# Output projection of two cross attentions: its tiles moved into the last loop steps, its bias added in pieces

## The edit

In both cross attentions the separate projection stage is gone. `project_out(t)` stands in the tensor program behind `turn(n)` of the last steps: in the first attention tile 0 at step 29, tile 1 at step 30, tiles 2 and 3 at step 31; in the second tile 0 at step 30, tiles 1 and 2 at step 31. The other tiles follow the last step's values, each waiting only for the two batches that its rows come from. The 7 filler products are removed. VectorE's adds are placed among its own last steps, and the late ones behind the last `move_o`. GpSimd adds the bias to one tile in each of the batches 5 to 12. The arithmetic is the same.

```diff
@@ -738,6 +738,14 @@
     high0, w0 = use * (B + 2), use * 2
     KV_BANK, O_BANK, TURN_BANK = 4, 5, 6
 
+
+    OUT_EARLY = {30: [0], 31: [1, 2]} if ahead else {29: [0], 30: [1], 31: [2, 3]}
+    OUT_BANKS = [4, 0, 1, 2, 3, 4, 0, 1] if ahead else [4, 4, 0, 1, 2, 3, 4, 0]
+    OUT_BIAS = range(5, 5 + TT)
+    OUT_LATE = range(OUT_EARLY[31][-1] + 1, TT)
+    out_done, bias_added = c.sem("out_done"), c.sem("bias_added")
+    following = c.norms.get(norm_use + 1)
+
     MAX_BANKS = ((0, 1), (1, 2), (2, 4))
 
     def sync(sp):
@@ -837,6 +845,19 @@
                                     v_tok[b % 2][:, t, chunk * P + 32 * i:chunk * P + 32 * i + 32],
                                     probs_t[:, t, i * P:(i + 1) * P], start=(t == 0), stop=(t == KT - 1))
             ins.then_inc(pv_done, 1)
+
+        def project_out(t):
+
+            pe.wait_ge(o_moved, b0 + 2 * t + 2)
+            if t == 0:
+                pe.wait_ge(kv_moved, kv0 + per * B)
+            if OUT_BANKS[t] in OUT_BANKS[:t]:
+                before = max(u for u in range(t) if OUT_BANKS[u] == OUT_BANKS[t])
+                pe.wait_ge(x_ready, TT * norm_use + before + 1)
+            for k in range(DC):
+                ins = pe.matmul(c.psum[:, OUT_BANKS[t], 0:D], c.o_feat[:, k, t * P:(t + 1) * P], wo[:, k, :],
+                                start=(k == 0), stop=(k == DC - 1))
+            ins.then_inc(out_done, 1)
 
         def turn_inverse(n):
             chunk = n % DC
@@ -868,9 +889,12 @@
                 project_v(b + 1, range(KT))
             elif not ahead and chunk and b + 2 < B:
                 project_k(b + 2)
+            for t in OUT_EARLY.get(n, ()):
+                project_out(t)
         values(steps - 1)
         turn_inverse(steps - 1)
-        keep_busy(c, pe, TURN_BANK, 7)
+        for t in OUT_LATE:
+            project_out(t)
 
     def scalar(act):
         weights.wait(act)
@@ -963,6 +987,15 @@
                 ins = dve.tensor_tensor(c.o_feat[:, :, at], own[:, :, 0, :], own[:, :, 1, :], ALU.add)
             ins.then_inc(o_moved, 1)
 
+        def add_out(t):
+            if t == 0:
+                dve.wait_ge(bias_added, out_use + 1)
+            dve.wait_ge(out_done, TT * out_use + t + 1)
+            dve.tensor_tensor(c.x_tok[:, t, :], c.psum[:, OUT_BANKS[t], 0:D], c.x_tok[:, t, :], ALU.add)\
+               .then_inc(x_ready, 1)
+            if following:
+                following.follow(dve, t)
+
         if not ahead:
             move_k(0)
         move_v(0)
@@ -971,9 +1004,15 @@
             move_k(1)
         for n in range(steps):
             b, chunk = divmod(n, DC)
+            if n == steps - 1:
+                for t in OUT_EARLY[n - 1]:
+                    add_out(t)
             invert(n)
             if n + 1 < steps:
                 max_rows(n + 1)
+            if n == steps - 2:
+                for t in OUT_EARLY.get(n - 1, ()):
+                    add_out(t)
             move_turned(n)
             if chunk == 0 and b:
                 move_o(b - 1)
@@ -983,7 +1022,11 @@
                 move_v(b + 1)
             elif not ahead and chunk and b + 2 < B:
                 move_k(b + 2)
+        for t in OUT_EARLY[steps - 1]:
+            add_out(t)
         move_o(B - 1)
+        for t in OUT_LATE:
+            add_out(t)
 
     def gpsimd(pool):
         def split_high(raw, parts):
@@ -1034,6 +1077,8 @@
         context_high(1)
         context_low(1)
         diagonal(1)
+
+        pool.wait_ge(c.sem("xn_ready"), TT * (norm_use + 1))
         for b in range(B):
             if b + 2 < B:
                 context_high(b + 2)
@@ -1044,10 +1089,14 @@
             widen(2 * b + 1)
             if beside:
                 beside.round(pool, b)
+            if b in OUT_BIAS:
+                t = b - OUT_BIAS[0]
+                ins = pool.tensor_tensor(c.x_tok[:, t, :], c.x_tok[:, t, :], bo[:], ALU.add)
+                if b == OUT_BIAS[-1]:
+                    ins.then_inc(bias_added, 1)
 
     s.sync, s.tensor, s.scalar, s.vector, s.gpsimd = sync, tensor, scalar, vector, gpsimd
-    out = out_projection(c, norm_use, out_use, c.o_feat, DC, wo, weights, [(o_moved, B * (use + 1))], bo)
-    return [s, out]
+    return [s]
```

## The program it belongs to

```python
x = x + xattn(layernorm(x), ctx_1024, mask, L0_xattn_*)     # 16 heads of 16
x = x + self_attention(layernorm(x), L0_attn_*)
x = x + quantized_ffn(layernorm(x), L0_ffn_*)
x = x + xattn(layernorm(x), ctx_1024, mask, L1_xattn_*)
x = x + self_attention_gated(layernorm(x), L1_attn_*)
x = x + experts_ffn(layernorm(x), L1_ffn_*)

def xattn(q_in, kv, mask, Wq, Wk, Wv, Wo, bo):
    q, k, v = q_in @ Wq, kv @ Wk, kv @ Wv                   # cut into 16 heads
    p = softmax(where(mask, q @ k.T / 4, -inf))
    return (p @ v).reshape(B, 64, 256) @ Wo + bo
```

## Where the time went without the edit

| what | value |
|---|---|
| time, 3 runs | 833.84 us (833.3 to 834.37) |
| profiled execution | 832.08 us, span 830.3 us |
| TensorE busy | 738.7 us (89%) |
| VectorE busy | 546.9 us (66%) |
| ScalarE busy | 382.2 us (46%) |
| GpSimd busy | 268.6 us (32%) |
| mean granted TensorE clock | 0.972 of full speed |
| line 352, output projections, share of the chain that ended last | 5% (all four of them) |
| bias pass at line 342 in the first cross attention | 4.53 us, from 151.42 |
| statistics operation of one tile (line 201) | 0.42 us |
| add of one tile (line 360) | 0.42 us |
| one o_feat write: line 963 / line 960, medians | 0.291 us / 0.281 us |
| last add ends, first / second cross attention | 163.84 / 559.90 us |

### Its profile

One profiled execution on the slowest core, in us unless ns is written; L12 is line 12 of the kernel. 1 busy time (PEld: TensorE's weight loads), 2 busy tenths in 40 slices (PEclk: granted clock), 3 DMA queues, 4 the chain that ended last, 5 costly groups with the idle time before them and its releaser, 6 DMA issues.

```text
span 830.3 us, 19413 instructions
## 1 busy us (share of the span) xinstructions
PE 738.7 (89%) x7664; PEld 541.5 (65%) x7666; DVE 546.9 (66%) x1242; ACT 382.2 (46%) x993; POOL 268.6 (32%) x318
## 2 busy tenths in 40 slices
PE   6899999799999997999679999989988869878997
PEld 3688888557777786857537666764454454636876
DVE  5578777634655544799657888868479842348677
ACT  1467766222433321276536777722356532322453
POOL 3656675362111600030125555421123103300351
PEclk9999999999999999999999999999979988979999
DMA  4411122021000210013001111600000000000011
GB/s 162 140 41 40 29 79 76 6 63 42 24 24 24 80 47 6 12 52 124 17 19 47 39 40 40 213 1 0 1 2 2 2 2 0 21 1 1 24 34 51
DMA packets 26049, 33.73 MB, mean 41 GB/s; under 512 B 3809, under 2 KB 17265, under 8 KB 25970
## 3 DMA queue, kind: packets, MB, share of 16 engines
q1 hardware_dynamic: 25970, 32.63, 12.7%
HBM read 31.55 MB, written 1.05 MB: 39 GB/s over the span
## 4 chain that ended last, share of the span: by engine, by line
PE 57%; DVE 21%; ACT 13%; issue 4%; DMA 2%; POOL 2%; SPq 0%; DVEq 0%; ACTq 0%; POOLq 0%
ACT L1p L893 7%; PE psum L1229 5%; PE psum L352 5%; PE psum L72 5%; PE psum L73 4%; PE psum L74 4%; PE psum L1200 3%; PE psum L823 3%; PE psum L1861 3%; PE psum L813 2%; PE psum L1759 2%; PE psum L836 2%; PE psum L1214 2%; PE psum L1255 2%; DVE L1nm L927 1%
## 5 line engine op out<-in xcount | busy, mean ns | idle before, releaser
L893 ACT ACTIVATE L0p<-psum,L0nm 128x256 f32<-128x256 f32 x128 | 59.0, 473 | 41.5 <-DVE L0nm L927 41.5
L893 ACT ACTIVATE L1p<-psum,L1nm 128x256 f32<-128x256 f32 x128 | 59.0, 473 | 32.9 <-DVE L1nm L927 32.9
L927 DVE TENSOR_REDUCE L1nm<-psum 128x1 f32<-128x256 f32 (+1 forms) x96 | 42.9, 502 | 6.7 <-PE psum L813 6.6
L1395 DVE TENSOR_REDUCE a_nm<-psum 128x8 f32<-128x512 f32 x16 | 11.0, 686 | 53.3 <-PE psum L1263 53.3
L927 DVE TENSOR_REDUCE L0nm<-psum 128x1 f32<-128x256 f32 (+1 forms) x96 | 42.9, 502 | 1.4 <-PE psum L813 1.4
L80 PE MATMUL psum<-ones_bf,identity_bf 128*128 128x512 bf16 x118 | 29.6, 405 | 7.5 <-POOL identity_bf L165 7.5
L2441 DVE SCALAR_TENSOR_TENSOR x_tok<-psum,m_prob,x_tok 128x256 f32<-128x256 f32 x64 | 26.9, 474 | 13.2 <-PE psum L74 13.2
L823 PE MATMUL psum<-identity,L1p 128*128 128x128 f32 x256 | 34.1, 277 | 0.0
L1229 PEld LDWEIGHTS psum<-ahead_ctx,a_xp 128*128 128x128 f32 x256 | 29.2, 192 | 6.3 <-issue 3.2
L823 PE MATMUL psum<-identity,L0p 128*128 128x128 f32 x256 | 33.2, 273 | 0.0
L1154 POOL TENSOR_TENSOR a_w_high<-ahead_ctx,ones 128x512 fp32r<-128x512 f32 x7 | 9.1, 1294 | 73.9 <-DMA ahead_ctx<-in_L_attn_pos 73.9
(11 more groups left out here) (334 smaller groups left out, 2273.6 us busy)
## 6 DMA issues: line engine op xcount, KB each, us to landing
L0ctx<-in_ctx SPq DMA_DIRECT2D x16, 256.0 KB, 2.7
ahead_ctx<-in_ctx SPq DMA_DIRECT2D x16, 256.0 KB, 2.6
L1ctx<-in_ctx SPq DMA_DIRECT2D x16, 256.0 KB, 2.6
ahead_ctx<-in_L_attn_w SPq DMA_DIRECT2D x8, 385.5 KB, 2.9
f_raw<-in_w_t SPq DMA_DIRECT2D x8, 256.0 KB, 3.4
x_tok<-in_x SPq DMA_DIRECT2D x2, 512.0 KB, 4.7
a_wo<-in_L_attn_out_kernel SPq DMA_DIRECT2D x1, 1024.0 KB, 7.1
m_up_raw<-in_L_ffn_W SPq DMA_DIRECT2D x8, 128.0 KB, 2.2
```

What stands on the lines that cost most here:

```text
L893: ins = act.activation(probs[slot][:, i, :], c.psum[:, i, 0:NKV], ACT.Exp, bias=neg_max[:, slot, i:i + 1], accum_out=row_sum[:, slot, i:i ...
L927: dve.tensor_reduce(neg_max[:, n % 2, low:high], c.psum[:, low:high, 0:NKV], AX.X, ALU.max, negate=True).then_inc(max_done, 1)
```

## A guess before measuring

Each cross attention was taken as bound by a serial tail, with VectorE setting the new end. Gains of 4.1 + 3.3 = 7.4 us, less 0.5 us for bias pieces, from 833.84 us gave 827.0 us, range 824.3 to 830.5.

## Timing with the edit

The kernel with the change takes 824.2 us (median of 4 runs, 822.38 to 826.57) against 833.57 us (4 runs, 832.52 to 834.37): ratio 0.99, 95% interval 0.9864 to 0.9936, so about 9.4 us less. The forecast was 827.0 us, in a range of 824.3 to 830.5.

A forecast was written before the change was run, and what follows sets the result against it.

The forecast's parts named there:

- The serial tail: Both cross attentions: eight projection tiles start only after the last batch's scaling, taking 7.14 and 7.15 us, 0.89 us a tile.
- What the tiles in the loop cost: Last values step: two tiles ahead need 1.78 us where 0.87 us is idle, moving the step back 0.91 us.
- The bias pass: GpSimd's tail in both attentions: moving the pass out returns about 0.5 us from the stretched write of the last o_feat.
- VectorE as what sets the end: End of both tails: four or five adds with statistics, 0.84 us each; last adds end 4.1 and 3.3 us earlier.
- The loop deduction: Inside each attention loop: 0.5 us taken off the gain for eight GpSimd bias pieces of about 0.57 us.
- The way to a slower kernel: Before the norm's rows TensorE idles about 1.5 us, clock falls in self attentions, bias pieces delay widening: 836 us; slower 0.04.

## Review

### Why the prediction was right in direction and short by 2.8 us

**The main cause.** The kernel got faster because the eight projection tiles of each cross attention no longer stand in one row behind the last batch's features: each waits for its own two batches only, and the first four (three in the second attention) run inside the last loop steps. Measured from the inverse copy of the last batch but one to the last add, the two tails went from 14.19 and 14.51 us to 9.36 and 10.22 us, 9.12 us together, and the medians moved by 9.4 us (833.57 to 824.2 us). It has three parts:

| what was run | tails, us | shorter than before | median, us |
|---|---|---|---|
| the kernel before | 14.19 and 14.51 | | 833.57; 833.73 beside the last four |
| the whole change | 9.36 and 10.22 | 9.12 | 824.2 |
| kernel before, bias in pieces alone | 13.70 and 13.89 | 1.11 | 830.94 |
| change with no tile in the loop | 12.03 and 12.04 | 4.63 | 829.28 |
| change with the late tiles waiting for all batches | 10.96 and 12.01 | 5.73 | 828.7 |
| kernel before without the seven filler products behind the last step | 15.63 and 16.18 | -3.11 | 835.69 |

The kernels with no tile in the loop and with late tiles waiting for all batches both add the bias in pieces, and write their last features in 0.29 and 0.48 us too, so both hold its 1.11 us. So tiles waiting for their own batches give 4.63 - 1.11 = 3.5 us, tiles in the loop 5.73 - 1.11 = 4.6 us, and 1.1 + 3.5 + 4.6 = 9.2 us is the whole change's 9.12: the parts add up within 0.1 us.

**The serial tail.** I took eight tiles at 0.89 us behind the last features as the path. Right: putting the late tiles back behind those features cost 9.12 - 5.73 = 3.4 us, and TensorE then stood idle for 1.33 and 1.52 us ahead of them.

**What the tiles in the loop cost.** I said that the two tiles ahead of the last values step would push it back by 0.91 us. From the inverse copy of the last batch but one to that of the last it was 154.36 - 149.65 = 4.71 us before and 157.78 - 152.29 = 5.49 us after: 0.78 us, and 0.78 us again in the second attention (4.70 us before, 5.48 after). Right within 0.13. What the slots are worth follows: four tiles of 0.89 us less 0.78 are 2.8 us and three less 0.78 are 1.9 us, and the tails with no tile in the loop were 2.67 and 1.82 us longer than with the whole change.

**The bias pass.** I took 0.5 us back in each attention from the write of the last features, which had been stretched by the bias pass on GpSimd. With the bias in pieces alone it fell from 0.79 to 0.29 us and the tails by 0.49 and 0.62 us. Right; in the second attention it was a little more than 0.5, because the pair of writes there takes 0.48 us undisturbed and not my 0.56, two medians added up, as the second starts before the first has ended. The long pass ended at 151.42 + 4.53 = 155.95 us and the stretched write at 156.09 us, just behind it. The Trainium skill, "SBUF — State Buffer", section "SBUF: two separate sides", says that the port pair shared by VectorE and GpSimd is locked for a whole instruction, and that a VectorE operation with two SBUF inputs needs it against a GpSimd operation that reads SBUF; the trace agrees, since that write has two such inputs and ended 0.14 us behind the pass, while the 0.42 us scaling, which reads PSUM, kept its length beside the pass.

**The step that failed: VectorE as what sets the end.** I had every late add and its statistics take 0.84 us on VectorE, starting behind the last features. The adds of the first attention came 0.67 and 0.77 us apart and then 0.86, TensorE's pace. An operation starts before the one ahead of it has ended: the statistics operation starts 0.33 us into a 0.42 us add. The trace of the kernel before had it already, with an add of 0.42 us at 554.30 and the next statistics operation at 554.64; adding up the two busy times hid it. So VectorE caught up and the end was set by TensorE: its last tile ended at 161.19 us and the last add started at 161.23. This term was too long, and the tails shortened by 4.83 and 4.29 us where I had 4.1 and 3.3.

**The loop deduction.** I took off 0.5 us for bias pieces in the loop. From the first batch's inverse copy to the fifteenth's, 41.81 to 149.65 us before and 44.46 to 152.29 us after, it is 107.84 and 107.83 us: nothing. The pieces took 0.73 us each, more than my 0.57, and only used time in which GpSimd was waiting. In the second attention it is 98.83 and 98.70 us. So the miss of 827.0 - 824.2 = 2.8 us is made of 1.7 us in the tails (1.3 us of it VectorE's start and pace, the rest that the last features came 0.28 and 0.15 us later than before instead of 0.4 each), these 0.5 us, and the 0.27 us by which the kernel before was faster than the time that I started from; the other 0.3 us is less than the runs' own spread.

**The way to a slower kernel.** I feared that TensorE would finish its filler early, stand idle for about 1.5 us ahead of the norm's rows and lose its clock there. It did not: the tails end when TensorE does, so the filler behind it starts as late against the last add as before, the idle time was 0.63 and 0.64 us in the two attentions as before, and with the change the granted clock is 1.00 in all the stretches of both tails and of the norms behind them. But the danger was real one step earlier: with the seven filler products ahead of the projection taken out of the kernel before, the clock fell to 0.50 in the projection, its 7.14 us became 8.59, and the kernel took 835.69 us (ratio 1.0029, interval 1.0006 to 1.0052). The change drops the fillers too, and TensorE goes straight from the last values step to real tiles. With the late tiles made to wait for all batches it stood idle for 1.33 and 1.52 us there and the clock stayed at 1.00, so the early tiles may help; no run takes that apart. The Trainium skill, "TensorE: Matmul & The Clock Gate", section "What's actually happening", gives two clock levels, 1.2 and 2.4 GHz, and says that activity is what releases the throttle; the 0.50 behind an idle stretch agrees.

### What to carry to other kernels

Where a stage ends in a loop over batches and the next needs only a few of them for each tile, let each tile wait for its own batches, and put the first ones at the idle times of the loop's last steps: here two tiles that overfilled a gap by 0.9 us cost 0.8 us, and each tile moved took about 0.89 us off the end. When two engines alternate behind each other, take the pace of a chain of short operations from start to start in the trace, not from the sum of their busy times. Filler products that nothing waits for are not free to delete: try it by itself, and look at the granted clock behind them. When single executions differ by the clock, compare the changed stretch from one fixed instruction to another, and leave the verdict on the whole to the medians.

### What the runs showed of the hardware

- Without fillers an idle time of 1.91 us ahead of the projection was followed by a granted clock of 0.50; TensorE had been busy for 1.12 us of the stretch of 152 to 154 us and for 0.22 us of that of 154 to 156 us. In the second attention 2.23 us of idle time went ahead of the same. In the kernel before an idle time of 1.74 us ahead of a values step left the clock at 1.00. An idle time of 1.33 us ahead of four late tiles, with two tiles in the gap before, left the clock at 1.00: 3.72 us for the 16 products of 128x256 with 4-byte elements, against 3.62 us with no wait.
- Spells at the lower clock that went with 2.64 and 2.65 us of longer time came at 20 to 30 and 310 to 320 us in the execution after, and one came at 600 to 620 us in that before, in parts of the program that are the same in both. Why there, these runs do not show.
- On VectorE an add of 0.42 us and a statistics operation of 0.42 us follow one another with 0.33 and 0.34 us from start to start, so the pair takes 0.67 us.
- A GpSimd add of 128x256 took 0.73 us in a loop step, where one of 128x2048 took 4.53 us, 0.57 us for each such part.
